# First attention of a two-layer cross-attention kernel: context product with the values stationary in four column groups, turned by TensorE, and a new order of the batch work

## The chip, the cores and the metric

The kernel runs on one core of one Trainium2 chip. The metric is the device time of one execution in microseconds (us), as the median of several runs.
## The reference

Input x is 4 batches of 256 tokens by 256, with a context of the same shape and a key mask. First layer: a pre-norm cross-attention with 16 heads of 16, then an MLP of width 1024. Second layer: two cross-attentions with 16 heads of 128 (each with one learned key and value) and an MLP. Cut to the first layer's attention:

```python
x = layer_norm(hidden_states, ln1_w, ln1_b)
q = (x @ q_w + q_b)  # and k, v of the context; 16 heads of 16
scores = jnp.einsum('bhqd,bhkd->bhqk', q, k) * scale
scores = jnp.where(mask, scores, mask_value)
attn = jax.nn.softmax(scores, axis=-1)
out = jnp.einsum('bhqk,bhkd->bhqd', attn, v)
out = out.transpose(0, 2, 1, 3).reshape(B, LQ, D)
hidden = out @ cproj_w + cproj_b + residual
y = gelu(layer_norm(hidden, ln2_w, ln2_b) @ fc_w + fc_b) @ proj_w + proj_b
return hidden + y
```

## The kernel before

Nearly every matrix product is made of three `fp32r` products of a high and a low half (`mm3`, lines 1193 to 1195), so a 256-column product of two 128-deep operands appears as three rows of one matmul each. The engines' instruction streams are written out by hand and joined by semaphores.

**The first layer** runs over 16 units: unit u is batch u // 4 and a group of four heads u % 4. A loop of `STEPS` steps (`NU + 5` = 21) is unrolled on each engine. In step n TensorE makes

- `scores0(n+1)` (L1306): scores of unit n+1 with the queries on the partitions, 24 matmuls in 32-row groups, into the four PSUM banks `rows4`;
- `kq0(n+2)`: keys and queries of unit n+2, 12 matmuls, and the mask added by a matmul of one row (L1291);
- `keyed0(n)` (L1318): the scores of unit n again, now with the keys on the partitions and the queries already shifted by the row's maximum, into the same four banks;
- `contexts0(n-1)` (L1342): the product of exp scores and values, and
- `shifts0(n+1)` (L1327): two transposes that turn the maxima.

VectorE makes `tops(n+1)` (L932 to L937: maximum over the four banks, split in two halves), `queries_shifted`, and the division of the context by its sum (L951, L953); ScalarE makes `exps0(n)` (L640) from the four banks. `scores0` of the next unit waits for `exps0(n)`, `keyed0(n)` waits for `tops(n+1)`.

In `contexts0` before, the exp scores are stationary: 32 matmuls of plain fp32, each 128 by 128 stationary against 64 columns of values (18 of them used), so the result has queries on the partitions.

**Batch work** is fitted into the steps by `begun(n, phase)`, which gives batch b in step 4b + phase: statistics and the first norm (`first_norm(0)`), `values0`, `turned0` (context transposed), `projected0`, `first_norm(1)`, `first_fc1` (four pieces of 24 matmuls) and `first_fc2` (two halves of 24). All these tiles and `kq0` take turns in two PSUM banks; `claim(k)` makes tile k wait until tile k-2 has been read. `tile_order()` must list them as TensorE issues them. A piece of `first_fc1` goes to ScalarE (`gelus`), VectorE (`gelu_hi`) and GpSimd (`gelu_lo`).

**The second layer's attentions** (`attention1`, twice) run rounds of 16 items. For item n TensorE makes `transposes(n)` (L1221, waits for `pt_lo` of item n-1), `scores(n+2)`, a piece of the projections, `context(n-1)` and a piece of the output projection.

## Time and profile before

| | |
|---|---|
| median of 3 runs | 964.16 us (958.24 to 968.35) |
| the profiled execution: time, span | 968.39 us, 966.6 us |
| TensorE (PE) busy, share of the span | 885.1 us, 92% |
| weight loads (PEld) | 801.5 us, 83% |
| VectorE (DVE), ScalarE (ACT), GpSimd (POOL) | 602.3, 535.8, 355.7 us |
| mean granted clock | 0.949 |

The page counts an engine as busy while an instruction runs on it. TensorE's matmuls overlap, so the length of one row is not the time it costs: that is the distance from its start to the next one's.

### The profile page before, as it was taken

What the parts mean: (1) busy time and instruction counts of PE and PEld (TensorE: products, weight loads), DVE (VectorE), ACT (ScalarE), POOL (GpSimd) and SP (SyncE); (2) the same over time, 40 slices, a digit from 0 to 9 for tenths busy, and PEclk for the clock granted to TensorE, in tenths of its full rate; (3) what the DMA queues carried; (4) which work ended last, traced back from release to release, by engine and by line L of the source; (5) the groups of instructions that cost most, each with busy time, mean ns of one, the idle gap of its engine ahead of it and who ended that gap; (6) DMA issues with size and microseconds to landing.
All of it is one profiled execution on the core that took longest, in us unless ns stands there. A gap on an engine that the chain in (4) does not pass through costs nothing.

```text
span 966.6 us, 18909 instructions
## 1 busy us (share of the span) xinstructions
PE 885.1 (92%) x6352; PEld 801.5 (83%) x6352; DVE 602.3 (62%) x1163; ACT 535.8 (55%) x1219; POOL 355.7 (37%) x531
## 2 busy tenths in 40 slices
PE   3899999987589999999999996999999999999698
PEld 3788888877578998998998885899889889889687
DVE  3547554432257767766776777776677677677744
ACT  2344635341337656756765863676577486576431
POOL 3234312051435335335434554543443443352500
PEclk8579999968799999999999998999999999999799
DMA  5411000020001011000101300010010010110001
GB/s 181 148 44 46 1 1 2 1 66 12 12 1 34 23 35 33 22 22 29 34 24 23 120 22 23 23 35 22 22 33 22 22 43 11 34 45 1 1 10 36
DMA packets 17708, 31.74 MB, mean 33 GB/s; under 512 B 2417, under 2 KB 6002, under 8 KB 17138
## 3 DMA queue, kind: packets, MB, share of 16 engines
q1 hardware_dynamic: 17074, 26.77, 9.1%
q10 hardware_dynamic: 576, 4.19, 1.1%
q8 instruction: 36, 0.59, 0.3%
q14 instruction: 22, 0.18, 0.1%
HBM read 29.91 MB, written 1.05 MB: 32 GB/s over the span
## 4 chain that ended last, share of the span: by engine, by line
PE 59%; DVE 7%; ACT 4%; issue 3%; ACTq 0%; DVEq 0%
PE ps_proj L1193 12%; PE ps_proj L1194 12%; PE ps_proj L1195 12%; PE ps_trans L1221 6%; PE ps_score L1193 3%; PE ps_score L1194 3%; PE ps_score L1195 3%; PE ps_ctx L1193 3%; PE ps_ctx L1195 2%; PE ps_ctx L1194 2%; DVE pt_lo L1150 2%; ACT probs L583 2%; DVE nmax L841 2%; DVE xn L826 1%; PE ps_score L1211 1%
## 5 line engine op out<-in xcount | busy, mean ns | idle before, releaser
L430 POOL TENSOR_SCALAR probs<-probs,rden 128x256 f32<-128x256 f32 x256 | 119.5, 480 | 234.8 <-DVE rden L847 234.4
L583 ACT ACTIVATE probs<-ps_score,nmax 128x257 f32<-128x257 f32 x256 | 118.1, 470 | 0.0
L401 POOL TENSOR_TENSOR w_lo<-w_raw,w_hi 128x512 fp32r<-128x512 f32 x72 | 92.5, 1287 | 51.8 <-ACT w_hi L562 51.8
L841 DVE TENSOR_REDUCE nmax<-ps_score 128x2 f32<-128x514 f32 x128 | 87.2, 681 | 11.7 <-PE ps_score L1195 11.6
L1150 DVE TENSOR_TENSOR pt_lo<-ps_trans,pt_hi 128x512 fp32r<-128x512 f32 x128 | 87.2, 682 | 5.3 <-ACT pt_hi L771 5.3
L771 ACT ACTIVATE pt_hi<-ps_trans 128x512 fp32r<-128x512 f32 x128 | 76.8, 600 | 22.1 <-PE ps_trans L1221 22.1
L1221 PE MATMUL ps_trans<-ident,probs 128*128 128x128 f32 x512 | 78.1, 275 | 11.2 <-DVE pt_lo L1150 11.1
L1193 PE MATMUL ps_proj<-ht_hi,w_lo 128*128 128x512 f32 (+1 forms) x192 | 77.2, 402 | 5.9 <-issue 3.7
L1193 PE MATMUL ps_score<-kt_hi,qt_lo 128*128 128x258 f32 x256 | 81.4, 318 | 0.0
L734 ACT ACTIVATE kt_hi<-ps_proj,cols 128x512 fp32r<-128x512 f32 x64 | 43.9, 687 | 62.8 <-PE ps_proj L1195 43.1
L749 ACT ACTIVATE cx_hi<-ps_ctx,cols 128x256 fp32r<-128x256 f32 x128 | 60.7, 475 | 28.2 <-PE ps_ctx L1195 23.7
L1100 DVE SCALAR_TENSOR_TENSOR kt_lo<-ps_proj,cols,kt_hi 128x512 fp32r<-128x512 f32 x64 | 48.0, 751 | 44.6 <-ACT kt_hi L734 44.0
L1221 PEld LDWEIGHTS ps_trans<-ident,probs 128*128 128x128 f32 x512 | 57.5, 141 | 21.2 <-POOL probs L430 15.3
L1193 PE MATMUL ps_ctx<-pt_hi,v_lo 128*128 128x256 f32 x256 | 73.2, 286 | 1.0 <-DVE cx_lo L1111 1.0
L1194 PE MATMUL ps_proj<-ht_lo,w_hi 128*128 128x512 f32 (+1 forms) x192 | 74.1, 386 | 0.0
L1195 PE MATMUL ps_proj<-ht_hi,w_hi 128*128 128x512 f32 (+1 forms) x192 | 74.1, 386 | 0.0
L1193 PE MATMUL ps_proj<-w_hi,cx_lo 128*128 128x256 f32 x256 | 72.8, 284 | 0.0
L1195 PE MATMUL ps_proj<-w_hi,cx_hi 128*128 128x256 f32 x256 | 72.4, 283 | 0.0
L1194 PE MATMUL ps_proj<-w_lo,cx_hi 128*128 128x256 f32 x256 | 72.4, 283 | 0.0
L1195 PE MATMUL ps_ctx<-pt_hi,v_hi 128*128 128x256 f32 x256 | 72.1, 282 | 0.0
L1195 PE MATMUL ps_score<-kt_hi,qt_hi 128*128 128x258 f32 x256 | 72.1, 282 | 0.0
L1194 PE MATMUL ps_ctx<-pt_lo,v_hi 128*128 128x256 f32 x256 | 72.0, 281 | 0.0
(154 smaller groups left out, 2652.6 us busy)
## 6 DMA issues: line engine op xcount, KB each, us to landing
w_raw<-in_weights SPq DMA_DIRECT2D x86, 256.0 KB, 2.7
vrow<-in_vrows ACTq DMA_DIRECT2D x2, 1024.0 KB, 5.4
x_sb<-in_x SPq DMA_DIRECT2D x4, 256.0 KB, 3.6
ct_raw<-in_ctxt SPq DMA_DIRECT2D x4, 256.0 KB, 3.4
vtmp<-in_vrows ACTq DMA_DIRECT2D x1, 1024.0 KB, 7.7
xn<-in_vrows ACTq DMA_DIRECT2D x1, 1024.0 KB, 9.8
out<-x_sb SPq DMA_DIRECT2D x2, 512.0 KB, 2.9
rows<-in_rows SPq DMA_DIRECT2D x1, 640.0 KB, 6.1
```

What stands on the lines that cost most here:

```text
L401: nc.gpsimd.tensor_tensor(w_lo[:, c:c + UNIT], w_raw[:, u % RING, :], w_hi[:, c:c + UNIT].bitcast(f32), ALU.subtract).then_inc(w_lo_ready, 1)
L430: last = nc.gpsimd.tensor_scalar(e, e, rden[:, n % LIVE, c:c + 1], 1.0, ALU.mult, ALU.mult)
L583: last = nc.scalar.activation(probs[:, n % LIVE, c, 0:width], score_banks(n, width)[:, c, :], ACT.Exp, bias=nmax[:, n % LIVE, c:c + 1], ac ...
L749: nc.scalar.activation(cx_hi[:, j % 2, b * S:(b + 1) * S], ps_ctx[:, 0:S], ACT.Identity, bias=cols[:, ds(it * GROUP + (_COLS["bv" + name][ ...
L771: nc.scalar.activation(pt_hi[:, n % 2, :], ps_trans[:, :], ACT.Copy).then_inc(A.pt_hi, 1)
L841: nc.vector.tensor_reduce(nmax[:, n % LIVE, :], score_banks(n, width), AX.X, ALU.max, negate=True)\
L1100: nc.vector.scalar_tensor_tensor(out=out, in0=src, scalar=bias, in1=hi.bitcast(f32), op0=ALU.add, op1=ALU.subtract).then_inc(A.kq_lo, 1)
L1150: nc.vector.tensor_tensor(pt_lo[:, n % 2, :], ps_trans[:, :], pt_hi[:, n % 2, :].bitcast(f32), ALU.subtract).then_inc(A.pt_lo, 1)
L1193: pe.matmul(out, wl, xh, start=start, stop=False)
L1194: pe.matmul(out, wh, xl, start=False, stop=False)
L1195: return pe.matmul(out, wh, xh, start=False, stop=stop)
L1221: last = pe.transpose(bank[:, kc * S + c * P:kc * S + (c + 1) * P], probs[:, n % LIVE, c, kc * P:(kc + 1) * P], ident[:, :])
```

## The change

Four edits. First, `contexts0` makes the values stationary: 32 columns per head at a time, each head of the unit in its own group of 32 columns of the array and of 32 partitions of PSUM, with 256 columns of exp scores moving. ScalarE copies the result to the new tile `slots0` (`slots_out`), and TensorE turns it by two transposes (`heads0`) into the other half of the same bank; VectorE divides from there. This adds a stage, so `STEPS` is `NU + 6` and the division of unit n-2 stands in step n. Second, the batch work has a new order: `values0` a step later, `projected0` in phase 6 instead of 5, `turned0` after the shifts, the halves of `first_fc2` in two steps (each a tile of its own), all four pieces of `first_fc1` at the end of their step. The output of the projection is added to x by `attended`, that of fc2 half by half by `second_added`. Third, `mask_row` and `mask_slot` have 128 rows, all but one zero. Fourth, in `attention1` `scores(n+2)` goes ahead of `transposes(n)`.

```diff
-PVN = 64
-VCOLS = H * VW + PVN - VW
+VCOLS = H * VW + SLOT - VW
...
+        slots0 = at("slots0", 10 * KB, [P, S])
...
-        mask_slot = at("mask_slot", 44 * KB + 256, [1, P], bf16)
-        mask_row = at("mask_row", 45 * KB, [1, NTOK], bf16)
+        mask_slot = at("mask_slot", 44 * KB + 256, [P, P], bf16)
+        mask_row = at("mask_row", 45 * KB, [P, NTOK], bf16)
...
-                for phase, names in ((8, ["fc2"]), (5, ["ct", "o"]), (-3, ["ln0"]), (-2, ["v"]), (6, ["ln1"]),
-                                     (7, ["fc1"])):
+                for phase, w in ((8, "fc2"), (9, "fc2"), (6, "o"), (-1, "v"), (5, "ct"), (-3, "ln0"), (6, "ln1"),
+                                 (7, "fc1")):
...
+            nc.gpsimd.memset(mask_row[:, :], 0.0).then_inc(mask_cleared, 1)
...
+            def slots_out(u):
+
+                act.wait_ge(A0.pv, u + 1)
+                if u:
+                    act.wait_ge(A0.heads, u)
+                nc.scalar.activation(slots0[:, :], ps_ctx[:, 0:S], ACT.Copy).then_inc(A0.slots, 1)
...
+                if n < NU:
+                    exps0(n)
+                if 0 < n <= NU:
+                    slots_out(n - 1)
                 if (b := begun(n, 5)) is not None:
                     context0_hi(b)
-                if (b := begun(n, 7)) is not None:
-                    gelus(b, 0)
-                    gelus(b, 1)
-                if n < NU:
-                    exps0(n)
-                if b is not None:
-                    gelus(b, 2)
-                    gelus(b, 3)
...
                 if n + 1 < NU:
                     tops(n + 1)
+                if 1 < n <= NU + 1:
+                    contexts0(n - 2)
...
+                for kc in range(QC):
+                    for j in HEADS:
+                        h = (g * GROUP + j) * VW
+                        last = pe.matmul(ps_ctx[head_rows(j), 0:S], v0[:, QC * b + kc, h:h + SLOT],
+                                         e0[:, u % E_SLOTS, j, kc * S:(kc + 1) * S], start=kc == 0, stop=kc == QC - 1)
+                last.then_inc(A0.pv, 1)
+
+            def heads0(u):
+
+                pe.wait_ge(A0.slots, u + 1)
                 for c in range(QC):
-                    for j in HEADS:
-                        r = c * GROUP + j
-                        for kc in range(QC):
-                            h = (g * GROUP + j) * VW
-                            last = pe.matmul(ps_ctx[:, r * PVN:(r + 1) * PVN],
-                                             e0[:, u % E_SLOTS, j, kc * S + c * P:kc * S + (c + 1) * P],
-                                             v0[:, QC * b + kc, h:h + PVN], start=kc == 0, stop=kc == QC - 1)
-                last.then_inc(A0.pv, 1)
+                    last = pe.transpose(ps_ctx[:, S + c * P:S + (c + 1) * P], slots0[:, c * P:(c + 1) * P], ident[:, :])
+                last.then_inc(A0.heads, 1)
...
                 if n + 1 < NU:
                     scores0(n + 1)
+                if 1 < n <= NU + 1:
+                    heads0(n - 2)
                 if n + 2 < NU:
                     kq0(n + 2)
                 if (b := begun(n, 8)) is not None:
                     first_fc2(b, 0)
-                if (b := begun(n, 5)) is not None:
-                    turned0(b)
-                if (b := begun(n, -2)) is not None and b > 0:
+                if (b := begun(n, 9)) is not None:
+                    first_fc2(b, 1)
+                if (b := begun(n, 6)) is not None:
+                    projected0(b)
+                if (b := begun(n, -1)) is not None and b > 0:
                     values0(b)
-                if (b := begun(n, 7)) is not None:
-                    first_fc1(b, 0)
-                    first_fc1(b, 1)
                 if n < NU:
                     keyed0(n)
                 if 0 < n <= NU:
                     contexts0(n - 1)
                 if n + 1 < NU:
                     shifts0(n + 1)
-                if (b := begun(n, 8)) is not None:
-                    first_fc2(b, 1)
                 if n == NU + 1:
                     pe.wait_ge(A0.exp, NU)
                     layer_norm(2, 0)
                 if (b := begun(n, 5)) is not None:
-                    projected0(b)
+                    turned0(b)
                 if (b := begun(n, -3)) is not None and b > 0:
                     first_norm(0, b)
                 if (b := begun(n, 6)) is not None:
                     first_norm(1, b)
                 if (b := begun(n, 7)) is not None:
-                    first_fc1(b, 2)
-                    first_fc1(b, 3)
+                    for i in range(NB_FC1):
+                        first_fc1(b, i)
...
                     for n in range(ITEMS + 1):
+                        if n + 2 < ITEMS:
+                            scores(n + 2)
                         if n < ITEMS:
                             transposes(A, n, first, ps_trans, n)
-                        if n + 2 < ITEMS:
-                            scores(n + 2)
```

On VectorE the order of the batch work follows TensorE's: per step `tops`, `contexts0(n-2)`, `kq0_lo`, `statistics(0)`, `second_added`, `attended` with `statistics(1)`, `values0`, `queries_shifted`, `context0_lo`, the two norms' `first_normalised`, their `first_norm_lo`, and the four `gelu_hi`.

## Rows read from the trace of the kernel before

**Rows 1.** The page: busy us, share of the span and instructions by engine.

```profile
PE 885.1 (92%) x6352; PEld 801.5 (83%) x6352; DVE 602.3 (62%) x1163; ACT 535.8 (55%) x1219; POOL 355.7 (37%) x531
```

**Rows 2.** Busy time by stretch: length, engines' busy us (instructions), granted clock, DMA.

```profile
35.74:71.52 35.78, 35.30 (x303) 31.80 (x303) 15.53 (x29) 13.83 (x20) 8.90 (x11) 0.68 0.30 104
71.52:115.83 44.31, 41.52 (x466) 37.88 (x466) 28.73 (x57) 22.29 (x31) 15.59 (x15) 1.00 0.08 25
115.83:166.75 50.92, 47.41 (x514) 43.67 (x514) 26.84 (x60) 23.38 (x32) 9.82 (x12) 1.00 0.01 2
166.75:191.08 24.33, 23.47 (x255) 21.64 (x255) 11.38 (x24) 10.35 (x15) 2.57 (x2) 1.00 0.01 1
191.08:272.32 81.24, 56.67 (x395) 54.36 (x395) 24.02 (x53) 23.24 (x37) 28.83 (x31) 0.75 0.09 27
272.32:905.00 632.68, 611.43 (x3986) 551.74 (x3987) 446.79 (x843) 412.69 (x1038) 270.05 (x437) 0.99 0.09 29
```

**Rows 3.** TensorE in order of time, step 3 of the first layer.

```profile
63.19 0.39 PE L1306 MATMUL ps_score<-k_hi,q_hi 32*128 32x256 f32 x4
...
65.01 0.28 PE L1291 MATMUL ps_proj<-mask_row,mask_slot 1*128 1x256 bf16 x1
65.22 0.38 PE L1193 MATMUL ps_proj<-ht_hi,w_lo 128*128 128x256 f32 x1
...
66.66 0.39 PE L1318 MATMUL ps_score<-q_hi,k_hi 32*128 32x256 f32 x4 [0.47 <-DVE shift L932]
...
67.57 3.79 PE L1342 MATMUL ps_ctx<-v,e 128*128 128x64 f32 x32
71.19 0.39 PE L1327 MATMUL ps_trans<-ident,shift 128*128 128x128 f32 x2
71.52 0.39 PE L1306 MATMUL ps_score<-k_hi,q_hi 32*128 32x256 f32 x4
```

**Rows 4.** TensorE: the start of one half of fc2, and what follows it.

```profile
118.92 0.36 PE L1193 MATMUL ps_proj<-f_hi,g_lo 128*128 128x256 f32 x1
...
121.95 0.39 PE L1318 MATMUL ps_score<-q_hi,k_hi 32*128 32x256 f32 x4
```

**Rows 5.** VectorE and ScalarE in step 3: the maxima and the exponentials.

```profile
64.22 2.29 DVE L932 TENSOR_REDUCE shift<-ps_score 128x8 f32<-128x2048 f32 x1 [0.29 <-PE ps_score L1306]
...
66.75 0.17 DVE L937 TENSOR_TENSOR shift<-shift,shift_hi 128x8 f32<-128x8 f32 x1
...
67.68 1.88 ACT L640 ACTIVATE e<-ps_score 128x2048 f32<-128x2048 f32 x1 [0.62 <-PE ps_score L1318]
```

**Rows 6.** VectorE, ScalarE, GpSimd: from the projection to the norms and the MLP.

```profile
140.97 0.69 DVE L973 TENSOR_TENSOR x_sb<-x_sb,ps_proj 128x512 f32<-128x512 f32 x1 [0.87 <-PE ps_proj L1195]
...
141.34 1.02 ACT L622 ACTIVATE xn<-ps_proj,cols 128x256 f32<-128x256 f32 x2 [3.92 <-PE ps_proj L1269]
142.39 0.63 ACT L625 ACTIVATE ht_hi<-xn 128x512 fp32r<-128x512 f32 x1
...
143.03 0.71 POOL L490 TENSOR_TENSOR rstd<-vare,half_pow 128x2 f32<-128x2 f32 x1
143.06 0.71 DVE L885 TENSOR_TENSOR ht_lo<-xn,ht_hi 128x512 fp32r<-128x512 f32 x1 [0.39 <-ACT ht_hi L625]
...
147.08 0.72 DVE L878 TENSOR_SCALAR xn<-x_sb,mv,rstd 128x256 f32<-128x256 f32 x2
...
158.10 1.28 POOL L504 TENSOR_TENSOR g_lo<-tmp,g_hi 128x512 fp32r<-128x512 f32 x1 [9.03 <-DVE g_hi L983]
```

**Rows 7.** TensorE at the lower clock, and its waits in the first layer's end.

```profile
42.39 7.09 PE L1342 MATMUL ps_ctx<-v,e 128*128 128x64 f32 x32
...
195.28 0.58 PE L1318 MATMUL ps_score<-q_hi,k_hi 32*128 32x256 f32 x4 [3.22 <-DVE shift L932]
...
248.01 1.08 PE L1269 MATMUL ps_proj<-ident,xn 128*128 128x128 f32 x4 [4.59 <-DVE xn L878]
```

**Rows 8.** What TensorE waited for from 272 to 905 us: total us, times, longest.

```profile
PE ps_trans L1221 <- DVE pt_lo L1150: 11.1, 32, 0.8
```

More of the change, by code:

```diff
@@ L299, in tile_order @@
                         continue
-                    order += [(names[0], b, i) for i in range(NB_FC1)] if names == ["fc1"] else [(w, b) for w in names]
+                    order += ([(w, b, i) for i in range(NB_FC1)] if w == "fc1" else
+                              [(w, b, phase - 8)] if w == "fc2" else [(w, b)])
             return {tile: k for k, tile in enumerate(order)}
@@ L980, in gelu_hi @@
                 if i == 0 and b > 0:
-                    dve.wait_ge(A0.tile, TILE[("fc2", b - 1)] + 1)
+                    dve.wait_ge(A0.tile, TILE[("fc2", b - 1, 1)] + 1)
                 dve.wait_ge(FFN[0].gelu, n + 1)
@@ L1019, in _ @@
                     statistics(0, b)
[L1020 to L1021 removed]
+                if (b := begun(n, 8)) is not None:
+                    second_added(b, 0)
+                if (b := begun(n, 9)) is not None:
+                    second_added(b, 1)
+                    statistics(2, b)
                 if (b := begun(n, 6)) is not None:
[L1023 to L1024 removed]
+                    attended(b)
+                    statistics(1, b)
+                if (b := begun(n, -1)) is not None and b > 0:
                     values0(b)
[L1026 to L1032 removed]
                 if n + 1 < NU:
                     queries_shifted(n + 1)
[L1035 to L1039 removed]
                 if n == NU + 1:
@@ L1042, in _ @@
                 if (b := begun(n, 5)) is not None:
-                    add_up("o", LN[0].biased, A0.acc, b)
-                    statistics(1, b)
+                    context0_lo(b)
+                if (b := begun(n, -4)) is not None and b > 0:
+                    first_normalised(0, b)
+                if (b := begun(n, 6)) is not None:
+                    first_normalised(1, b)
                 if (b := begun(n, -3)) is not None and b > 0:
@@ L1049, in _ @@
                 if (b := begun(n, 7)) is not None:
-                    gelu_hi(b, 2)
-                    gelu_hi(b, 3)
+                    if b == 0:
+                        dve.wait_ge(vrow_ready, 2)
+                    for i in range(NB_FC1):
+                        gelu_hi(b, i)
             def ffn(s):
@@ L1383, in first_fc2 @@
             def first_fc2(b, t):
-                k, nf = TILE[("fc2", b)], F // P
+                k, nf = TILE[("fc2", b, t)], F // P
+                claim(k)
                 if t == 0:
-                    claim(k)
                     pe.wait_ge(FFN[0].lo, (b + 1) * NB_FC1)
@@ L1437, in _ @@
                 if (b := begun(n, 7)) is not None:
-                    first_fc1(b, 2)
-                    first_fc1(b, 3)
-            pe.wait_ge(FFN[0].acc, B)
+                    for i in range(NB_FC1):
+                        first_fc1(b, i)
+            pe.wait_ge(FFN[0].acc, 2 * B)
             def ffn(s, g, norm):
```

72 lines of the change are left out of this document (35 added, 37 removed).

## The prediction

> **What bounds the kernel now.** I read the page first: TensorE is busy 92% of the span and no other engine reaches two thirds [rows 1]. A share over the whole span says nothing of a stage, so next I cut the span by what runs in it [rows 2]. From 272 to 905 us (the two long attentions) TensorE is busy 611 of 633 us at the full clock. The first layer is looser: from 71.52 to 191.08 us (steps 4 to 13, the first three rows after the startup's) it is busy 112.4 of 119.6 us, in the startup 35.3 of 35.8 us but at a clock of 0.68, and from 191.08 to 272.32 us, its end, only 56.7 of 81.2 us at 0.75. Then I went through one step in order of time [rows 3]. It lasts 71.52 - 63.19 = 8.33 us, and TensorE waits 0.47 us of it. The context product alone takes 71.19 - 67.57 = 3.62 us, 32 matmuls at 0.113 us. So in the middle TensorE's work is the bound, and the context is 43% of a step without batch work.
>
> The second view of that step is the loop through the four score banks, which limits it once TensorE's work shrinks. Scores take 0.91 us (as long as the keyed ones, 66.66 to 67.57), VectorE's maximum starts 0.12 us after them and lasts 2.29 us [rows 5], the keyed scores follow after 0.15 us (0.91 us), the exponentials after 0.11 us (1.88 us), then some 0.07 us to the next scores: 0.91 + 0.12 + 2.29 + 0.15 + 0.91 + 0.11 + 1.88 + 0.07 = 6.44 us. A plain step can gain 1.9 us and no more.
>
> **The context in column groups.** The new product has 8 matmuls of 256 columns where 32 of 64 stood. No row of before has plain fp32 with 256 columns, nor groups of columns at work together. If the price goes with the columns, one costs 4 x 0.113 = 0.45 us, and all eight in a row 3.62 us, exactly as before: the upper bound. If a matmul costs what an fp32r one of 256 columns does, (121.95 - 118.92)/24 = 0.126 us [rows 4], two rounds of four cost 0.25 us: the lower bound. The four 32-row matmuls of a score come as one group at the pace of one, 24 in 0.91 us [rows 3], which is 0.15 us a group of four; I take the column groups to overlap like them: two rounds of 0.45 us and 0.1 us for a change of shape, 1.0 us. The added two transposes cost what the shifts' two do, 71.52 - 71.19 = 0.33 us. Net -2.3 us of TensorE a unit, -37 us in 16 units, of which the loop above leaves a part only.
>
> ScalarE's copy of the result is a 128x256 activation out of PSUM, about 0.5 us by the norm's two in 1.02 us [rows 6]. It is queued behind the exponentials and the turning waits for it; both lie under the next step's scores. If that cover went it would cost 0.5 us a unit. VectorE's division stands after the maximum, where `keyed0` doesn't wait for it.
>
> **The mask.** The memset runs on GpSimd while the inputs load, nothing. The two changes of shape around the one-row matmul go: 16 x 0.2 = 3 us of TensorE work, counted in the steps below.
>
> **The new order, step by step.** TensorE blocks: scores 0.91, turning 0.33, keys and queries 1.9 (before 66.66 - 63.19 - 0.91 - 0.47 = 2.1 [rows 3]), keyed 0.91, context 1.0, shifts 0.33, 24 three-part matmuls 3.03 [rows 4], so values or projection (12) 1.5, four transposes 0.53. After the keyed scores the exponentials need 2.06 us in any case.
> - Step 4k (first half of fc2): 0.91 + 0.33 + 1.9 + 3.03 + 0.91 = 7.1, then 2.06: 9.1 us.
> - Step 4k+1 (second half): 7.1, then context, shifts and eight transposes, 2.4: 9.5 us.
> - Step 4k+2 (projection, second norm): 5.6 us to the end of the keyed scores. Now a new wait: the second norm stands in the step of its projection, where before it had a step in between. Its path is add, statistics and GpSimd's power, 143.74 - 140.97 = 2.77 us, and the normalisation 0.72 us, with gaps 3.6 us [rows 6]. VectorE gets to the add late: it first waits at its `first_norm_lo` for ScalarE (1.02 + 0.63 us, behind exponentials, copy and context) and only then makes the step's maximum (2.3 us). I find the add about 7.3 us into the step, the norm's transposes at 10.9, the end at 11.4 us. TensorE stands for about 2.7 us.
> - Step 4k+3 (values, four pieces of fc1): 0.91 + 0.33 + 1.9 + 1.5 + 0.5 (waiting for the maximum, late again) + 0.91 + 1.33 = 7.4, and fc1 6.06: 13.5 us. GpSimd's 1.28 us a piece [rows 6] is under TensorE's 1.5.
>
> Steps 8 to 11 sum to 43.5 us against 50.92. Steps 4 to 7 have no fc2: 6.4 + 6.8 + 11.4 + 13.5 = 38.1 against 44.31. Steps 12 and 13: 9.1 + 9.2 = 18.3 against 24.33. Together 99.9 against 119.6 us: **-19.7 us**. The 2.7 us stalls can cost the clock: before it fell to 0.5 near 195 us, TensorE had waited 3.22 us [rows 7]. I add **+5 us** for that (0 to 10).
>
> **The startup** runs at the lower clock, where the context costs 7.1 us [rows 7] and would cost 2.0. Two such units and a shorter third step would save 9 us. But the stretch's clock of 0.68 [rows 2] means that the full level came for its last 13 us, in step 2, whose `values0` now stands in step 3; a step later at the low level costs some 4 us. **-5 us** (-9 to +4).
>
> **The end** (steps 14 to 21). At the full clock, with the prices above:
> - 14: the projection waits 1.1 us for its low half, the maximum stands behind that, the norm follows at 8.9: 9.4 us.
> - 15: 1.02 + 0.63 + 0.71 us and gaps, 2.7, to the norm's low half [rows 6], fc1 6.1, and 0.6 for exponentials ahead of the first gelu: 9.4 us.
> - 16: 2.9 us until the last gelu piece has its low half (some 0.9 gelu, 0.4 copy, 1.28 GpSimd, gaps), fc2 3.0, context 1.0: 6.9 us.
> - 17: 1.0 for copy and turning, fc2 3.0, then 3.0 for add, statistics and normalising ahead of the second layer's first norm, 1.5 for twelve transposes: 8.5 us.
> - 18: 2.0 us that the new order adds, as `projected0(3)` now follows `turned0(3)` with nothing between; projection 1.5, norm 3.7 + 0.5: 7.7 us.
> - 19 to 21: 2.7 + 6.1, 2.8 + 3.0, 3.0: 17.6 us; 1.8 to the next stage.
>
> Together 61 us. The waits are like those of before (the norm alone 4.59 us [rows 7]), which went with a clock of 0.75 [rows 2]; I add 9 us for the same. 70 against 81.2 us: **-11 us** (-20 to -5).
>
> **The long attentions.** The transposes wait 32 times, 11.1 us in all, for the step before on VectorE [rows 8]. Scores (six matmuls, 0.7 us) ahead of them fill such a wait, except at the last two items of a round, which have none left. The turned item comes at most 0.7 us later and is wanted an iteration later. **-6 us** (-10 to 0).
>
> **Sum.** -19.7 + 5 - 5 - 11 - 6 = -36.7 us: 968.4 to 931.7 us for the profiled execution. That one was 0.44% above the median of the runs, so the median should go to 964.2 x 931.7/968.4 = 927.6, **928 us**. All parts at their good bounds give 906, at their bad ones 954; half way to both, its own range is 917 to 941.
>
> **The rivals.**
> 1. The column groups don't overlap and the product keeps its 3.62 us. Steps 4k and 4k+1 grow by 1.6 and 2.6 us, 4k+3 by 2.5; 4k+2 hides it under the norm. Per four steps 50.2 against 50.9 us. Left are the end (-6), the long attentions (-6) and some 3 us: **949 us**. For it: no row shows such groups. Against: the row groups do overlap.
> 2. The new norm wait takes the place of the context's time: steps 6, 10 and 14 lose the clock, at 5 us each (10 more than in the sum), the end keeps 5 us of its 11, the startup nothing of its 5: 928 + 10 + 6 + 5 = **949 us**. For it: 2.7 us is near the 3.22 us of before. Against: fc1, 6 us without a gap, follows.
> 3. Slower: the clock stays at 1.2 GHz through the first attention, with TensorE's work thinner in every step. It was low in most of the startup although TensorE was busy 35.3 of 35.8 us [rows 2]. TensorE's work in four steps is 4 x 5.4 + 2 x 6.06 + 2 x 1.5 + 3 x 0.53 = 38 us; at the low level 76 us, 32 more than 43.5. The 36.7 us are gone after 1.15 such groups (some 87 us at the low clock); at two groups the time is 928 + 64 = **992 us**. Against: from 71 to 191 us the clock was full through 7 us of waits [rows 2].
>
> **How the numbers follow.** Forecast 63%, rivals 14, 14 and 8%, 1% else. The range goes from 908, next to all good bounds, to 956 us, which takes in the first two rivals with half of the forecast's spread beyond them. Three runs spread from 958 to 968, so about 1% is what can be told from no change: below 954.5 is faster. Forecast and three quarters of rivals 1 and 2 give 0.84; same 0.09; slower 0.07.
>
> **What would show it.** Eight `ps_ctx` matmuls starting in groups of four, some 0.9 us between the first and the end; plain steps of 6.5 us; TensorE waiting 2 to 3 us for `xn` in steps 6, 10, 14; the waits for `pt_lo` down to a third; the clock at 1.00 from step 4 to 13. I am wrong if the `ps_ctx` rows come 0.45 us apart one by one, if VectorE's queue (the maximum behind `first_norm_lo` or `gelu_hi`) sets more steps than 4k+2 and 4k+3, or if the granted clock falls in the middle.

## The result, and the profile after

The changed kernel takes 923.2 us (median of 4 runs, 922.1 to 924.1); the kernel before took 966.3 in the same job (4 runs, 958.2 to 969.1). The ratio is 0.958 [0.954, 0.962]: faster; the forecast was 928, the range 908 to 956. The profiled execution went from 968.4 to 922.7 us, its span from 966.6 to 920.7. Medians below are over all runs of a kernel and ratios over its fast runs alone: two of the twelve runs of the kernel with the scores first, and one of those of the kernel before in the last job, lay over 1.5% above the fastest of their kernel, and without its two the scores first have a median of 953.0.

The same cut by stage as in [rows 2]: steps 2 and 3, 4 to 7, 8 to 11, 12 and 13, the end, the long attentions.

```profile
34.07:57.35 23.28, 19.07 (x259) 14.18 (x259) 15.44 (x29) 13.61 (x21) 7.54 (x9) 0.93 0.45 160
57.35:95.81 38.46, 31.71 (x410) 25.96 (x410) 26.66 (x54) 22.04 (x36) 16.50 (x16) 1.00 0.10 29
95.81:141.64 45.83, 40.25 (x458) 34.15 (x457) 28.96 (x62) 21.73 (x34) 9.85 (x13) 0.93 0.01 2
141.64:160.30 18.66, 16.76 (x215) 14.11 (x215) 11.89 (x24) 7.97 (x11) 2.99 (x3) 1.00 0.00 1
160.30:236.78 76.48, 49.77 (x367) 43.78 (x367) 25.80 (x59) 24.53 (x45) 29.08 (x31) 0.73 0.09 28
236.78:869.00 632.22, 611.00 (x4002) 556.43 (x4003) 453.53 (x859) 417.75 (x1044) 273.77 (x442) 0.99 0.09 29
```

The first number behind a window is its length. Steps 4 to 13 (rows two to four) fell from 119.6 to 102.95 us (some 1.5 us of it is one batch's projection, 12 matmuls, which the new order puts into step 14), and TensorE, which had filled 94% of them, is now busy 88.7 of the 102.95: waits have become part of the bound. The startup ends at 57.35 instead of 71.52 us, the end fell by 4.8 only, still at a clock of 0.73. The last window stops before the last MLP; from the first 512-wide product to the end of the span it was 966.6 - 272.3 = 694.3 us and is 920.7 - 236.8 = 684.0.

A plain step (step 4), TensorE in order of time, to hold against [rows 3]; bracketed is the idle time ahead of a row and what ended it:

```profile
57.35 0.39 PE L1326 MATMUL ps_score<-k_hi,q_hi 32*128 32x256 f32 x4 [0.70 <-ACT e L642]
...
58.26 0.44 PE L1368 MATMUL ps_ctx<-ident,slots 128*128 128x128 f32 x2
...
59.25 0.28 PE L1311 MATMUL ps_proj<-mask_row,mask_slot 128*128 128x256 bf16 x1
59.29 0.36 PE L1213 MATMUL ps_proj<-ht_hi,w_lo 128*128 128x256 f32 x1
...
60.81 0.39 PE L1338 MATMUL ps_score<-q_hi,k_hi 32*128 32x256 f32 x4 [0.57 <-DVE shift L941]
...
61.73 1.07 PE L1360 MATMUL ps_ctx<-e,v 128*32 128x256 f32 x16
62.73 0.44 PE L1347 MATMUL ps_trans<-ident,shift 128*128 128x128 f32 x2
63.86 0.39 PE L1326 MATMUL ps_score<-k_hi,q_hi 32*128 32x256 f32 x4 [0.69 <-ACT e L642]
```

The context product lasts 62.73 - 61.73 = 1.00 us where it took 3.62, and the mask's matmul stands 0.04 us ahead of the next one instead of 0.21. The step lasts 6.51 us. TensorE waits for the exponentials and for the maximum in it: the loop through the score banks is the bound, as the 6.44 us of the prediction had it.

What TensorE waits for in the long attentions, which answers to [rows 8] (total us, times, longest):

```profile
PE ps_trans L1241 <- DVE pt_lo L1170: 4.7, 9, 1.3
```

### The profile page after: what moved, and what is told of

The parts are those of the page before. It is cut to its first block, busy times and chain, and to the rows that moved or that the text cites. A ratio compares the mean times of both kernels' runs of the same rounds, so it can differ in the third digit from the quotient of the medians.

```text
span 920.7 us, 18486 instructions
## 1 busy us (share of the span) xinstructions
PE 831.6 (90%) x6128; PEld 744.5 (81%) x6128; DVE 604.1 (66%) x1167; ACT 533.5 (58%) x1229; POOL 356.2 (39%) x532
## 4 chain that ended last, share of the span: by engine, by line
PE 68%; DVE 4%; ACT 2%; issue 2%; POOL 0%; ACTq 0%; DVEq 0%
PE ps_proj L1213 13%; PE ps_proj L1215 13%; PE ps_proj L1214 13%; PE ps_trans L1241 6%; PE ps_score L1213 4%; PE ps_score L1214 4%; PE ps_score L1215 4%; PE ps_ctx L1213 3%; PE ps_ctx L1214 3%; PE ps_ctx L1215 3%; DVE xn L834 1%; DVE pt_lo L1170 1%; PE ps_score L1231 1%; ACT probs L585 1%; ACT xn L574 0%
## 5 line engine op out<-in xcount | busy, mean ns | idle before, releaser
L1213 PE MATMUL ps_proj<-ht_hi,w_lo 128*128 128x512 f32 (+1 forms) x192 | 80.2, 418 | 6.0 <-issue 3.7
L1213 PE MATMUL ps_score<-kt_hi,qt_lo 128*128 128x258 f32 x256 | 72.3, 282 | 0.0
L1214 PE MATMUL ps_score<-kt_lo,qt_hi 128*128 128x258 f32 x256 | 72.2, 282 | 0.0
```

The lines of the kernel that those rows point to most:

```text
L1213: pe.matmul(out, wl, xh, start=start, stop=False)
L1214: pe.matmul(out, wh, xl, start=False, stop=False)
```

## The experiments

Step 4 begins with its first score matmul, step 14 likewise, the end closes with the first 512-wide product. All in us, the stages from one profiled execution each, the last column the median of all runs.

| kernel | to step 4 | steps 4-13 | end | rest | median |
|---|---|---|---|---|---|
| before | 71.5 | 119.6 | 81.2 | 694.3 | 964.4 |
| mask alone | 61.2 | 119.6 | 81.2 | 694.3 | 959.5 |
| scores first alone | 66.3 | 122.8 | 78.3 | 683.5 | 954.0 |
| column groups alone | 59.7 | 113.1 | 74.9 | 694.4 | 943.0 |
| order alone | 71.2 | 121.4 | 87.1 | 692.9 | 970.9 |
| all but column groups | 63.5 | 122.3 | 87.8 | 682.4 | 960.9 |
| all but the order | 57.3 | 113.7 | 75.5 | 683.7 | 930.6 |
| after | 57.4 | 103.0 | 76.5 | 684.0 | 923.2 |
| after, halves of a head together | 56.9 | 103.0 | 76.5 | 684.0 | 921.3 |
| after, one column group | 61.1 | 119.0 | 82.9 | 683.9 | 948.4 |
| after, three moves | 56.5 | 102.0 | 65.3 | 682.7 | 910.9 |
| after, moves at the end | 56.4 | 102.8 | 69.0 | 683.7 | 913.9 |
| after, GpSimd later | 58.1 | 102.9 | 78.2 | 682.9 | 924.8 |
| after, fourth version | 56.1 | 102.8 | 69.2 | 683.9 | 914.2 |

The runs of the kernel before have medians of 962.6 to 964.4 us in the jobs of these experiments.

**One part at a time.** First the mask, on the kernel before:

```
-        mask_slot = at("mask_slot", 44 * KB + 256, [1, P], bf16)
-        mask_row = at("mask_row", 45 * KB, [1, NTOK], bf16)
+        mask_slot = at("mask_slot", 44 * KB + 256, [P, P], bf16)
+        mask_row = at("mask_row", 45 * KB, [P, NTOK], bf16)
...
+            nc.gpsimd.memset(mask_row[:, :], 0.0).then_inc(mask_cleared, 1)
...
```

> The kernel before with the mask in 128 rows and nothing else. Theory 1 (the mask is worth its two changes of shape a unit, 16 x 0.2 us, where TensorE is the bound): -3 us, and the startup stays at the lower clock until about 58 us. Theory 2 (the mask is why the startup shrank by some 14 us instead of 5: without the two gaps a unit the clock comes early): -9 to -14 us, the clock at 1.00 from some 26 us on, and the runs lie as close together as those of the changed kernel (2 us) instead of 11 us apart.

959.5 us (957.7 to 961.7, 12 runs), ratio 0.996 [0.994, 0.998]. No step of the middle is shorter by more than 0.02 us, although the changes of shape went from each: the waits take it up. The keyed scores of step 3 in this kernel, to hold against [rows 3], where they wait 0.47 us:

```profile
56.34 0.39 PE L1320 MATMUL ps_score<-q_hi,k_hi 32*128 32x256 f32 x4 [0.75 <-DVE shift L934]
```

Both steps last 8.33 us: 0.28 us of TensorE's work went, and the wait grew by as much. What TensorE does between the scores and the keyed scores lies under VectorE's maximum, and a plain step of the kernel before is no shorter without a part of it. The context product stands outside that stretch, behind the keyed scores, and its time counts. In the profiled executions the whole difference lies in the startup. The two rows are of the mask alone, from 44 to 50 and 50 to 56 us; the last three numbers are the granted clock, the DMA share and GB/s.

```profile
44.00:50.00 6.00, 5.44 (x63) 4.95 (x59) 4.71 (x8) 3.69 (x7) 2.54 (x2) 1.00 0.24 70
50.00:56.00 6.00, 5.59 (x64) 5.03 (x62) 2.93 (x4) 2.33 (x5) 2.52 (x2) 1.00 0.30 90
```

The clock is full there, while in [rows 2] the stretch to 71.5 us has 0.68. In the profiled executions this is worth 10 us, in the medians 5: the runs of before spread over 10 us, those of the mask alone over 4, near the low end of before's. Why the edit brings the clock up earlier isn't shown, and 5 us are about what two executions differ by here: the next kernel leaves the startup as it was and has 66.3 in the table for 71.5.

Second, the scores ahead of the transposes in the long attentions:

```
+                        if n + 2 < ITEMS:
+                            scores(n + 2)
                         if n < ITEMS:
                             transposes(A, n, first, ps_trans, n)
-                        if n + 2 < ITEMS:
-                            scores(n + 2)
```

> The kernel before with the scores ahead of the transposes in the long attentions and nothing else. Theory 1 (a wait of the transposes costs its idle time and the start of the pipe behind it, 0.16 us, so 32 waits hold 16 us and two thirds of them go): -10 us, the waits for pt_lo from 11.1 to about 4.7 us. Theory 2 (the idle time alone counts, as in the prediction): -6 us.

954.0 us (947.3 to 963.1, 12 runs), 0.989 [0.986, 0.992]. The rest falls from 694.3 to 683.5 us, 10.8, and in the nine other kernels that have this part it is 682.4 to 684.0: it adds to the others without a loss. That is the size of the first theory, and the trace shows its reason. The rest of the two kernels, before and with the scores first:

```profile
272.32:966.60 694.28, 662.71 (x4296) 597.46 (x4296) 479.14 (x900) 430.71 (x1064) 279.01 (x448) 0.99 0.09 28
```

```profile
267.38:950.80 683.42, 657.85 (x4296) 598.99 (x4296) 478.21 (x900) 431.37 (x1064) 279.14 (x448) 0.99 0.10 28
```

The idle time falls by 6.0 us, and the same 4296 matmuls keep TensorE busy for 4.9 us less. Two transposes of the kernel before, one without and one with a wait, each with the row ahead of it:

```profile
539.33 0.28 PE L1195 MATMUL ps_ctx<-pt_hi,v_hi 128*128 128x256 f32 x1
539.45 0.38 PE L1221 MATMUL ps_trans<-ident,probs 128*128 128x128 f32 x2
...
542.57 0.28 PE L1195 MATMUL ps_ctx<-pt_hi,v_hi 128*128 128x256 f32 x1
543.16 0.30 PE L1221 MATMUL ps_trans<-ident,probs 128*128 128x128 f32 x1 [0.31 <-DVE pt_lo L1150]
```

Without a wait the transposes start 0.12 us after the row ahead, with one 0.59 us: the 0.31 us of idle time and 0.28, the whole length of the row ahead. So a wait here costs its idle time and 0.16 us more. The waits fall from 32 to 9, and 23 x 0.16 = 3.7 us come on top of the 6.4 us of their idle time, together 10.1 of the 10.8.

Third, the column groups with the turning, in the old order. Here VectorE's division, a step later than before, stands behind the maximum:

```
+                for kc in range(QC):
+                    for j in HEADS:
+                        h = (g * GROUP + j) * VW
+                        last = pe.matmul(ps_ctx[head_rows(j), 0:S], v0[:, QC * b + kc, h:h + SLOT],
+                                         e0[:, u % E_SLOTS, j, kc * S:(kc + 1) * S], start=kc == 0, stop=kc == QC - 1)
...
+                if 1 < n <= NU + 1:
+                    heads0(n - 2)
```

> The kernel before with the context product in column groups (copy, turning, division a step later), in the old order of the batch work, one-row mask, old order in the long attentions. Theory 1 (the time comes from the product, the order is worth little): -25 to -32 us. Rival (the new order is what lets TensorE use the time): less than -15 us, TensorE's waits in the first layer grow by over 10 us instead.

943.0 us (939.8 to 945.3, 6 runs), 0.978 [0.974, 0.982]: 21 us, less than the first theory's 25 to 32, more than the rival's 15.

Fourth, the order alone (the tile order, the steps of TensorE and the lists of the other engines; the old product asks for one wait more, for the exponentials ahead of the last keyed scores):

```
-                for phase, names in ((8, ["fc2"]), (5, ["ct", "o"]), (-3, ["ln0"]), (-2, ["v"]), (6, ["ln1"]),
-                                     (7, ["fc1"])):
+                for phase, w in ((8, "fc2"), (9, "fc2"), (6, "o"), (-1, "v"), (5, "ct"), (-3, "ln0"), (6, "ln1"),
+                                 (7, "fc1")):
...
```

> The kernel before with the new order of the batch work alone: old context product (the exp scores stationary, no copy and no turning), one-row mask, old order in the long attentions; one wait for the exponentials is added ahead of the last keyed scores, which the turning stood for. Theory 1 (the product carries the gain): 0 to -8 us, from the end of the layer; the new wait for the second norm is hidden under the long product. Rival (the order carries it): -15 us or more.

970.9 us (967.0 to 975.6, 9 runs), 1.007 [1.004, 1.010]: slower by 0.7%, which neither theory had. In the profiled executions most of it lies in the end, 87.1 us for 81.2, to which the moved projection adds 1.5. This kernel also keeps VectorE's division a step later than before and behind the maximum, which only the new product asks for. The context product waits for it in step 14 (VectorE, then TensorE; the bracket names the exponentials of the next unit, which end at about the same time and which the product doesn't need), and another 1.4 us in step 15:

```profile
199.21 0.29 DVE L950 TENSOR_TENSOR c<-ps_ctx,rden 128x128 f32<-128x128 f32 x1
199.65 6.68 PE L1349 MATMUL ps_ctx<-v,e 128*128 128x64 f32 x32 [1.97 <-ACT e L640]
```

The kernel before has no wait of the context product there. So the 6.5 us are the price of the new order and of the late division together, and no run separates the two. The singles add up to -4.9 - 10.4 - 21.4 + 6.5 = -30 us; the change brought 41 to 43. Some 12 us come only from two parts together.

**Which two.** The change without its column groups, and the change without its order:

```
...
-                        last = pe.matmul(ps_ctx[head_rows(j), 0:S], v0[:, QC * b + kc, h:h + SLOT],
-                                         e0[:, u % E_SLOTS, j, kc * S:(kc + 1) * S], start=kc == 0, stop=kc == QC - 1)
+                            last = pe.matmul(ps_ctx[:, r * PVN:(r + 1) * PVN],
+                                             e0[:, u % E_SLOTS, j, kc * S + c * P:kc * S + (c + 1) * P],
+                                             v0[:, QC * b + kc, h:h + PVN], start=kc == 0, stop=kc == QC - 1)
...
```

> The changed kernel with the context product put back as it was (the exponentials stationary, 16 products of 64 columns a unit, no turning), so order, mask and scores together. If the parts simply add: 964 - 5 (mask) - 10 (scores) + 6.5 (order) = 956, and the column groups are then worth 33 us in the new order against 21 alone in the old one. The first rival of the prediction priced this kernel's sums at 949, since it took the new order at a gain of its own. If the order with mask and scores makes more than the singles, it comes out at 945 or below.

> The whole change but for the order of the batch work. If the parts add: 964 - 21 - 5 - 10 = 928, so the new order is worth 5 us or less on top of the rest although it costs 6.5 alone, and the wait of the turned context for VectorE's division (6.7 us in three places with the column groups alone) is what it takes away. Rival: mask and scores don't add to the column groups, 935 or above, and the order is worth 12.

960.9 us (953.1 to 964.4, 10 runs), 0.997 [0.993, 1.000], and 930.6 us (930.4 to 932.0, 4 runs), 0.966 [0.960, 0.972]. The first can't be told from the kernel before; it has the late division too. All but the order adds as the singles do, within 3 us (964.4 - 4.9 - 10.4 - 21.4 = 927.7). The order costs some 12 us on top of mask and scores (960.9 against 964.4 - 4.9 - 10.4 = 949.1, a sum of the singles, as the two weren't run together), and on top of these and the column groups it brings 930.6 - 923.2 = 7.4. The middle shows it: steps 4 to 13 of all but the column groups, of all but the order, and of the whole change (length, then TensorE's busy time; the clock is third from the end).

```profile
63.45:185.72 122.27, 113.15 (x1219) 105.58 (x1219) 66.28 (x139) 48.23 (x68) 28.04 (x29) 0.96 0.03 10
```

```profile
57.28:170.96 113.68, 94.74 (x1090) 77.44 (x1090) 67.69 (x138) 59.57 (x90) 29.31 (x30) 0.92 0.03 11
```

```profile
57.35:160.30 102.95, 88.72 (x1078) 74.22 (x1079) 67.51 (x138) 51.74 (x81) 29.34 (x30) 0.97 0.04 12
```

Before, TensorE stood for 119.6 - 112.4 = 7.2 us here [rows 2]. With the old product the new order leaves 9.1 us of idle time in a stretch that TensorE's work fills, so there is little for it to take away. The new product in the old order takes 17.7 us off TensorE but leaves it idle for 18.9. The new order then takes 4.7 us of idle time and 6.0 of busy time away. Of the busy time some 1.5 us is the projection that now stands in step 14 (1078 matmuls for 1090); the rest goes with the clock, 0.97 instead of 0.92. What it removes is seen in the waits of steps 4 to 13 in the kernel without it:

```profile
PE ps_proj L1371 <- DVE c L966: 7.5, 3, 2.8
PE ps_proj L1206 <- DVE q_lo L932: 3.6, 2, 2.0
...
PE ps_ctx L1353 <- ACT e L642: 1.9, 1, 1.9
```

In the old order `turned0` stands in the same step behind the turning of the last unit's heads, so TensorE waits for VectorE's division, which is queued behind a 2.3 us maximum (first row). The kernel before has no such wait: it comes with the division's later place, which the column groups bring. In the new order `turned0` is at the end of the step, and this row is gone.

**Do the column groups work at once?** The changed kernel with its eight products in another sequence:

```
-                for kc in range(QC):
-                    for j in HEADS:
+                for j in HEADS:
+                    for kc in range(QC):
```

> The changed kernel, the same eight products a unit, but the two halves of a head one behind the other, so that neighbours stand in the same column group except where the head changes. If the 1.01 us come from four column groups that run at once: a product alone 0.43 (1.01 for two rounds of four, with the start), five rounds one after the other make 2.1 us a unit, 1.1 us more in each of 16 units, +17 us: 940. If eight narrow products are just short and the order doesn't matter: 1.01 us a unit again, 923.

921.3 us (917.8 to 922.4, 4 runs), 0.955 [0.949, 0.961]: no difference, so either the groups aren't the cause, or each takes its own next product without waiting for another's. The next kernel tells these apart: in the same sequence, from the second unit on all heads in one group; it leaves three quarters of the context out.

```
-                        last = pe.matmul(ps_ctx[head_rows(j), 0:S], v0[:, QC * b + kc, h:h + SLOT],
+                        last = pe.matmul(ps_ctx[head_rows(0 if u else j), 0:S], v0[:, QC * b + kc, h:h + SLOT],
```

> The changed kernel with the two halves of a head behind each other, and from the second unit on all four heads of a unit in one column group of 32 (its output is then wrong: three quarters of the context are left out; the number and the shape of the products are the same). If the 1.01 us a unit come from column groups that work at once, eight products of 0.38 us stand behind one another, 3.0 us a unit, 2 us more in each of 15 units: 950. If a product of 32 columns is short by itself and the groups have no part in it: 1.01 us again, 921.

948.4 us (947.2 to 950.2, 4 runs), 0.985 [0.979, 0.992]. One unit in that kernel:

```profile
65.47 3.64 PE L1360 MATMUL ps_ctx<-e,v 128*32 128x256 f32 x16
69.04 0.44 PE L1347 MATMUL ps_trans<-ident,shift 128*128 128x128 f32 x2
```

The eight products take 69.04 - 65.47 = 3.57 us in one group and 1.00 in four. The sixteen records (two for each plain fp32 product) start 0.216 us apart here; in the changed kernel, and with the halves together, four start within 0.04 us and the next four 0.2 us later. So the groups do work at once, and that is the whole gain of the product: narrow products alone give 3.57 for 3.62 us. The time of 948.4 is also that of the first rival, whose condition this kernel makes true.

**What is late now.** The waits that remain in the middle and the end of the changed kernel were the target of the last four kernels. Three moves in one:

```
                                         negate=True).then_inc(A0.top, 1)
+                if divide is not None:
+                    contexts0(divide)
...
+                if (b := begun(n, -2)) is not None and b > 0:
+                    values0(b)
...
+                if (b := begun(n, 5)) is not None:
+                    turned0(b)
                 if n == NU + 1:
                     pe.wait_ge(A0.exp, NU)
                     layer_norm(2, 0)
-                if (b := begun(n, 5)) is not None:
-                    turned0(b)
```

> The changed kernel with three moves. (1) VectorE's division stands right behind the maximum, ahead of the two small operations of its split: the context product's waits for it (1.03, 1.96, 1.03 us) go, -4. (2) The next batch's values are computed ahead of the turning that waits for the second norm, where 2.75 and 3.12 us were idle: 1.6 us of TensorE work each under the wait, -3, and -1.7 if the clock doesn't fall there. (3) The first long attention's normalising stands ahead of the MLP's last addition on VectorE, and TensorE's turned context ahead of that layer norm: waits of 3.73 and 1.89 us go, -5. Sum -12 to -14: 923 to 910. Rival: each wait comes back at the next dependence, 920 or above.

910.9 us (908.3 to 914.1, 4 runs), 0.947 [0.941, 0.953]: the lowest median of this study, 1.3% below the change, though its interval overlaps with that of the next kernel. The size came out, the places didn't: the middle gave 1.0 us, the end 11.2. In the middle the waits came back. TensorE in step 5, and in steps 6 and 7 of this kernel:

```profile
70.18 0.44 PE L1349 MATMUL ps_trans<-ident,shift 128*128 128x128 f32 x2 [1.73 <-DVE shift L948]
...
81.60 0.63 PE L1291 MATMUL ps_proj<-ident,xn 128*128 128x128 f32 x4 [1.19 <-DVE xn L887]
87.02 0.39 PE L1340 MATMUL ps_score<-q_hi,k_hi 32*128 32x256 f32 x4 [1.97 <-DVE shift L941]
```

The division ahead of the split takes the context product's 1.03 us away in step 5 and makes the shift 1.73 us late. The values under the norm's wait shorten it from 2.75 to 1.19 us, but in step 7 they had covered VectorE's maximum: the keyed scores wait 1.97 instead of 0.53 us. Of the 11.2 us of the end, the end moves make 7.5 by the next kernel; the other 3.7 fit the division's move, as the context product's wait of 1.96 us in step 14 is not among the waits of this kernel. No run has that move by itself, so this isn't shown. The moves at the end alone, the third part of the diff above and VectorE's normalising ahead of its addition:

```
+                if n == NU + 1:
+                    normalised(2, 0)
                 if (b := begun(n, 8)) is not None:
                     second_added(b, 0)
```

> The changed kernel with the first long attention's normalising ahead of the MLP's last addition on VectorE, and TensorE's turned context ahead of that layer norm: two moves in one step. The stretch from step 14 to the first 512-wide product should fall from 76.5 by 3.7 (the layer norm's wait) and 0.9 (the projection's wait, halved as in the kernel with all three moves), and the middle stay at 103: -5, 918. If the whole 11 us that the three moves gave in that stretch come from here: 912.

913.9 us (912.3 to 917.5, 6 runs), 0.950 [0.945, 0.955]. TensorE from step 17 to the projection, first in the changed kernel, then with the moves:

```profile
201.79 1.94 PE L1231 MATMUL ps_score<-ident,xn 128*128 128x128 f32 x8 [3.73 <-DVE xn L834]
203.52 1.06 PE L1378 MATMUL ps_proj<-ident,c 128*128 128x128 f32 x4
206.47 0.55 PE L1213 MATMUL ps_proj<-w_hi,ht_lo 128*128 128x256 f32 x1 [1.89 <-issue]
```

```profile
196.60 0.60 PE L1378 MATMUL ps_proj<-ident,c 128*128 128x128 f32 x4
197.03 1.04 PE L1231 MATMUL ps_score<-ident,xn 128*128 128x128 f32 x8
199.08 0.36 PE L1213 MATMUL ps_proj<-w_hi,ht_lo 128*128 128x256 f32 x1 [1.01 <-issue]
```

The wait of 3.73 us is gone, that of 1.89 halved, and the eight transposes take 1.04 us for 1.94, since the clock didn't fall in a wait ahead of them. So 4.6 us of waits gave 7.5. The largest waits of the end, six of 13.0 us in all in the changed kernel for which the profile names no releaser, were left as they are.

Then the stretched operations of VectorE. In step 14 of the changed kernel (start, length, engine):

```profile
161.75 4.99 POOL L403 TENSOR_TENSOR w_lo<-w_raw,w_hi 128x512 fp32r<-128x512 f32 x4 [16.39 <-ACT w_hi L564]
161.98 2.28 DVE L941 TENSOR_REDUCE shift<-ps_score 128x8 f32<-128x2048 f32 x1
164.30 1.24 DVE L944 CAST shift_hi<-shift 128x8 fp32r<-128x8 f32 x1
...
165.57 1.19 DVE L946 TENSOR_TENSOR shift<-shift,shift_hi 128x8 f32<-128x8 f32 x1
166.68 0.20 DVE L960 RECIPROCAL rden<-ps_ctx 128x8 f32<-128x8 f32 x1
```

The cast and the subtraction last seven times what the subtraction takes in [rows 5] (0.17 us) while GpSimd subtracts, and the division behind them, which ends at 167.20 us, keeps the context product waiting for 1.96 us, to 167.35. (The profile puts this wait down to the exponentials that end at 167.32, but those are the next unit's, which this product doesn't wait for.) So GpSimd's subtractions went one step later:

```
-                for u in SPLIT_L1A_AT.get(n, ()):
+                for u in {14: (0, 1, 2, 3, 4, 5), 15: (6,), 18: (7,)}.get(n, ()):
                     split_lo(ROUND_L1A, u)
```

> The changed kernel with GpSimd's first four subtractions of the long attention's weights one step later in its program, behind the two norms of step 14, so that it rests while VectorE splits the maximum of step 14. If VectorE's small operation waits out GpSimd's: the copy of 1.24 and the subtraction of 1.19 us are 0.17 each, the context product's wait of 1.96 and the norm's chain behind it shorten by 2 us: 921. If their length has another cause, they stay at 1.2 us and the time at 923; if GpSimd's work is late for the long attention, it is slower than 923.

924.8 us (921.4 to 925.2, 6 runs), 0.960 [0.956, 0.965]: no gain. The same operations, then ScalarE and TensorE a little later:

```profile
165.00 0.17 DVE L944 CAST shift_hi<-shift 128x8 fp32r<-128x8 f32 x1
...
165.21 0.17 DVE L946 TENSOR_TENSOR shift<-shift,shift_hi 128x8 f32<-128x8 f32 x1
...
177.17 0.63 ACT L564 ACTIVATE w_hi<-w_raw 128x512 fp32r<-128x512 f32 x1 [5.36 <-DMA w_raw<-in_weights]
...
183.12 0.39 PE L1213 MATMUL ps_proj<-ht_hi,f_lo 128*128 128x256 f32 x1 [4.13 <-ACT tmp L666]
```

The cause is shown: without GpSimd's work beside them the operations are short and the wait of 1.96 us is gone. But a weight's slot now comes free late, ScalarE stands 5.36 us for the load into it, the last exponentials and the MLP's gelus behind it, and TensorE waits 4.13 us for a gelu.

The fourth version puts the two end moves, GpSimd's later subtractions and the values under the norm together, and one piece of fc1 ahead of the keyed scores:

```
+                if (b := begun(n, 7)) is not None and n < NU:
+                    first_fc1(b, 0)
                 if n < NU:
                     keyed0(n)
...
```

> The moves at the end and on GpSimd of the last two, and in the middle the next batch's values under the wait for the second norm, this time with one of the MLP's four tiles put in their old place, where TensorE waits for the maximum (that wait took 1.43 of the 1.6 us back in the kernel with three moves). 923 - 5 to - 11 (end) - 2 (GpSimd) - 1.5 in each of two steps (middle): 907 to 913. Rival: the tile waits there for what VectorE has queued behind the maximum, and the middle stays at 102.

914.2 us (912.7 to 916.6, 6 runs), 0.950 [0.946, 0.955], not to be told from the end moves alone. The maximum is covered again (0.54 us ahead of the keyed scores of step 7), and the wait is found one product further on, at the third piece of fc1 in steps 7 and 11:

```profile
PE ps_proj L1213 <- ACT tmp L666: 3.2, 2, 1.6
```

Steps 4 to 13 are 102.0 to 103.0 us in the six kernels that have the four column groups and the new order.

## Why the prediction was right, and where its terms weren't

The sum was 36.7 us, measured were 45.9 of the span (71.5 - 57.4 = 14.2, 16.6, 4.8 and 10.3). Three terms were too small (the startup by 9.2 us, the long attentions by 4.3, the middle by 1.9) and one too large (the end by 6.2), and the startup, the end and the long attentions each lay outside the bounds given for them. That the forecast lies within 5 us of the median is partly luck, as the errors cancelled in part. Of the signs by which the prediction was to be wrong, one showed: the clock fell in the middle, in steps 10 and 11. Another showed in part: VectorE's queue, with the division in it, held up step 5, a step 4k+1.

- **What bounds it**: held for the changed kernel. 2.6 us of the context product went from each unit for 0.3 of turning, and a plain step fell by 1.8, to 6.51 us, the loop's time. For the kernel before, "TensorE's work" was too wide: the part of it under the maximum doesn't count, as the mask alone shows.
- **The context in column groups**: held, 1.00 us for 1.0, and the kernel with one group shows the reason. One part of its working was unsound: the 32 rows of [rows 3] are 16 products with two records each, so the upper bound compared records with products. With the price of a record going by its columns, 16 records of 0.45 us would have been 7.2 us; that one group came out at 3.57, next to the 3.62 of the bound, is luck. In one group a product costs 2 x 0.216 = 0.43 us, the 0.45 of the prediction, though the price per column isn't the same: the old ones took 3.62 us for half as many columns. The Trainium skill ("TensorE: Matmul & The Clock Gate", Part 3) has 2.38 times for three groups; the prediction's estimate from it, 3.2 times for four, gave 1.1 us; measured is 3.57/1.00, 3.6 times.
- **VectorE's division costs nothing**: failed. The keyed scores don't wait for it, as the prediction says, but the next unit's context product does: 1.03 us in step 5, 1.96 in step 14, 1.03 in step 15. The step that failed is that only `keyed0` was asked about; the late division also brought the wait of the turned context in the old order, 7.5 us in three steps, which the new order then took away.
- **The mask**: the work went (0.21 to 0.04 us ahead of the next matmul), but counting it in the steps gave nothing in the steps of before, where it lies under the maximum and other waits. Whether the steps with fc2 gain by it in the new order no run tests. Its effect on the startup was missed.
- **The new order, step by step**: steps 4 to 7 were to take 38.1 us and took 38.46, steps 12 and 13 18.3 and 18.66, steps 8 to 11 43.5 and 45.83. The stall for the second norm was priced at 2.7 us and is 2.75 and 3.12:

```profile
81.94 0.63 PE L1289 MATMUL ps_proj<-ident,xn 128*128 128x128 f32 x4 [2.75 <-DVE xn L887]
```

```profile
125.52 1.09 PE L1289 MATMUL ps_proj<-ident,xn 128*128 128x128 f32 x4 [3.12 <-DVE xn L887]
```

  The second row's transposes take 1.09 us for 0.63: the granted clock is 1.00 from 117.6 to 124.5 us and 0.64 from there to 134.0, and step 11 took 15.1 us where step 7 took 13.3. Of the 5 us set aside for this, about 2 were used in that step. The steps were priced with the column groups in them, and this is where the order pays: alone, with the late division, it costs 6.5 us, where the first rival, at the old product's time, still had it gain.
- **The startup**: -14.2 us for -5, outside the bound of -9. The term assumed that the full clock comes a step later; it was on for most of the time from 26 us. In one profiled execution each, the mask alone gives 10 and the column groups alone 12; all but the order 14; but scores alone, which doesn't touch it, has 5. Against the median, not the profiled execution, it is less, since that one lay above the middle of before's spread.
- **The end**: -4.8 us for -11, just outside the bound of -5. The steps were priced at the full clock, with 9 us for its fall; the difference to the sum of 61 is 15. By the starts of the turning at 171.75, 183.99 and 194.75 us step 14 took 11.45 us for 9.4, about the context product's wait of 1.96 us for the division; steps 15 and 16 took 12.2 and 10.8 for 9.4 and 6.9, at the low clock for fc1 and the first half of fc2 (5.46 us for 3.0). The kernel with the end moves shows that such waits cost more than their idle time: 7.5 us for 4.6.
- **The long attentions**: -10.3 us for -6, and -10.8 alone. The prediction kept a remainder of the 11.1 us for the last two items of a round; the 9 waits left do sum to 4.7, so 6.4 came from this row as forecast. The term failed in its price of a wait, the idle time alone: with the 0.16 us more that each of the 23 waits cost, it would have been 10.1.
- **The rivals**: the first had its condition made true by the one-group kernel, 948.4 for the 949 priced, though by another sum (startup -10, middle and end within 2, long attentions -10). Without the column groups' edits at all it is 960.9. The second saw its wait, in the size of the forecast, and in steps 10 and 11 the clock's fall too, at some 2 us, but not its time, as the startup gave 14 us. The third did not come about.

## What to carry to other kernels

Where several products use a part of the array's columns, put them in different column groups; their sequence mattered little here, but in one group the same work took 3.6 times as long. Price an order of work together with what it is to cover: this one, the late division included, cost 6.5 us with a long product, and the order brought 7.4 with a short one, and one part at a time would have dismissed it. Work that lies under another engine's time is worth nothing until that time is shorter, so ask of each block which wait ends behind it. A wait costs more than the idle time that the profile shows: 0.16 us more for each in the long attentions. Before a tile is moved into a wait, look at the wait it covers where it stands now: in three kernels the stall reappeared at the next dependence, and what turned into gain were waits in the first layer's end.

## What the runs showed of the hardware

- A small VectorE operation that meets a GpSimd subtraction ends with it: in step 14 VectorE's subtraction ends at 165.57 + 1.19 = 166.76 us, GpSimd's last at 161.75 + 4.99 = 166.74; with GpSimd elsewhere both take 0.17 us. The 2.28 us maximum out of PSUM beside the same subtractions isn't longer than in [rows 5]. The Trainium skill ("SBUF — State Buffer", Who interferes with whom) says that VectorE's casts and its operations with two inputs in SBUF can contend with GpSimd for a port pair under an exclusive lock, and that its reductions never do; the traces agree.
- Products of different column groups aren't held back by one that waits for its own group: with the halves of a head behind each other, 921.3 us and four records still starting together. The Trainium skill ("TensorE: Matmul & The Clock Gate", Part 3) has matmuls start and end strictly in program order; by that the sequence would have cost some 1.1 us more a unit, as was expected of that kernel if the groups work at once, and the measurement decides against it here.
- A plain fp32 product of 128x32 by 256 columns leaves two records, 0.216 us apart at the full clock.
